# Mixture-of-experts block on one core: gates' DMAs issued by ScalarE, stores and loads by SyncE

## The chip, the core and the metric

The kernel runs on one core of a Trainium2 chip. The metric is the device time of one execution in microseconds (us). Engines are named as on the profile's page: PE (TensorE), DVE (VectorE), ACT (ScalarE), POOL (GpSimd), SP (SyncE). A DMA is issued by an engine's sequencer; on the page SPq and ACTq mark such issues.

## What is computed

```python
x_in   = silu(bn1(einsum('bchw,oc->bohw', x, w1)))        # 256 -> 128 channels
tokens = x_in as [32*80*80, 128]
probs  = softmax(tokens @ router_w.T + router_b)           # 4 experts
wd     = the two largest of probs, divided by their sum, at their experts; 0 elsewhere
ye     = silu(ebn(einsum('nc,eoc->neo', tokens, ew[:, :, :, 1, 1])))
out    = silu(bn3(einsum('neo,ne->no', ye, wd) @ w3.T))    # 128 -> 256 channels
return out + x
```

x is 32 x 256 x 80 x 80 in float32 (210 MB in, 210 MB out).

## The kernel before

The 204,800 pixels are cut into 400 chunks of 512. A chunk is one column block for every matmul: x arrives as 128 partitions x 2 x 512. Every product is made in three matmuls, from a high and a low part of both operands. The engines are programmed one by one, each with its own list of instructions, and meet through semaphores only. Each engine runs a `step(s)` for s from -10 to 404, in which it works on several chunks at different stages (`high_x(s + 10)`, `token_silu(s + 8)`, `expert_silu(s, 2)`, `output_silu(s - 2, 0)` on ScalarE, and so on); the order within a step is written out by hand. Inner buffers are small: one PSUM bank for each expert's result (`ps_y`), for the tokens and for the output.

The gates are made for a pair of chunks at a time. PE's router product gives logits; VectorE transposes them, GpSimd, VectorE and ScalarE rank them and compute the weights; VectorE's `turn_gates` transposes the weights into `weight_T` (semaphore `gates_turned`). Then two kinds of DMA follow:

- the *row write* (`gates_to_rows`, one a pair, L299): `weight_T` of 16 KB goes to `gates_dram` in device memory. It waits for `gates_turned` and for the broadcasts of the pair that used the same slot (`gates_in`); its end counts up `gates_out`.
- the *broadcast* (`gates_to_all`, one a chunk, L307): one row of 8 KB is read by all 128 partitions into `gates`, 1 MB in all. It waits for `gates_out` of its pair and for the last product of the chunk four before, whose slot of `gates` it takes (`product_made[3]`); its end counts up `gates_in`, for which VectorE's first product of the chunk (`mul(n, 0)`, L657) waits.

Beside them each chunk has one load of x (L272, into a ring of 16 chunks) and one store of the output (L499, from a ring of 5 chunks), each 512 KB. Both wait for `res_added`, GpSimd's addition of x (`residual`, L417). Where a chunk crosses from one image to the next, 16 times, load and store are two DMAs of 256 KB.

Before the change ScalarE issues the store of chunk s - 4 in the middle of step s, and SyncE issues everything else, in an order that three numbers set:

```python
ROWS_AT = 5.00   # row write of pair n at n - 5.00
ALL_AT = 3.90    # broadcast of n at n - 3.90
LOAD_AT = 3.20   # load of chunk n + 16 at n + 3.20
```

What ScalarE's other instructions of the steady loop are: `out_ring` L508 output SiLU, `mix_hi` L491 copy, `flip` L467 and `tanh_gap` L475 (small, once a pair), `ps_tok` L450 SiLU of the tokens, `ps_y` L481 SiLU of an expert, `tok_hi` L459 copy, `x_hi` L444 copy of x.

Of the kernel before, what the change touches and what calls it, by code (L numbers as in the profile page):

```python
# [5 lines left out]
P = 128  # L6
# [29 lines left out]
FOLD_LATE_AT = -6  # L36


ROWS_AT = 5.00
ALL_AT = 3.90  # L40
LOAD_AT = 3.20

EARLY_CHUNKS = 4

# [3 lines left out]
def moe_conv_kernel(  # L48
# [41 lines left out]
    with ctx:  # L90
# [176 lines left out]
        @block.sync  # L267
        def _(sp):
            def load(n):
                for image, off, at, wide in parts_of(n):  # L270
                    at += n % X_CHUNKS * CHUNK
                    sp.dma_start(x_ring[:, :, at:at + wide], x_v[image, :, :, off:off + wide])\  # L272
                        .then_inc(x_loaded[n % X_CHUNKS], 16)

            load(0)
            with nc.allow_non_contiguous_dma(reason="batch norm parameters, once"):
                for dst, bn1, ebn, bn3 in ((bn_v, bn1_v, ebn_v, bn3_v), (bn_g, bn1_g, ebn_g, bn3_g),
                                           (bn_b, bn1_b, ebn_b, bn3_b), (bn_m, bn1_m, ebn_m, bn3_m)):
                    sp.dma_start(dst[:, 0:1], bn1.rearrange("(p a) -> p a", a=1)).then_inc(params_in, 16)
                    sp.dma_start(dst[:, 1:1 + E], ebn.rearrange("e p -> p e")).then_inc(params_in, 16)  # L280
                    sp.dma_start(dst[:, 1 + E:NBN], bn3.rearrange("(j p) -> p j", p=P)).then_inc(params_in, 16)
            sp.dma_start(rb[:, :], router_b.rearrange("(a e) -> a e", a=1).to_broadcast([P, E])).then_inc(params_in, 16)
            sp.dma_start(w1_raw[:, :], w1).then_inc(params_in, 16)
            sp.dma_start(rw_raw[:, :], router_w).then_inc(params_in, 16)

            def next_load(n):

                if n + X_CHUNKS < n_chunks:
                    sp.wait_ge(res_added, n + 1)
                    load(n + X_CHUNKS)  # L290

            def gates_to_rows(n):

                slot = n // 2 % PAIR_SLOTS
                sp.wait_ge(gates_turned, pair(n) + 1)
                if n >= 2 * PAIR_SLOTS:
                    for m in (n - 2 * PAIR_SLOTS, n - 2 * PAIR_SLOTS + 1):
                        sp.wait_ge(gates_in[m % GATE_SLOTS], 16 * (m // GATE_SLOTS + 1))
                sp.dma_start(gates_dram[slot].rearrange("n b e c -> (n b e) c"), weight_T[:, slot]).then_inc(gates_out, 16)  # L299

            def gates_to_all(n):

                sp.wait_ge(gates_out, 16 * (n // 2 + 1))
                if n >= GATE_SLOTS:
                    sp.wait_ge(product_made[E - 1], n - GATE_SLOTS + 1)
                row = gates_dram[n // 2 % PAIR_SLOTS, n % 2].rearrange("b e c -> (b e c)").rearrange("(a c) -> a c", a=1)
                sp.dma_start(gates[:, n % GATE_SLOTS].rearrange("p b e c -> p (b e c)"),  # L307
                             row.to_broadcast([P, E * CHUNK])).then_inc(gates_in[n % GATE_SLOTS], 16)


            for n in range(1, X_CHUNKS):
                if n == EARLY_CHUNKS:
                    sp.dma_start(ew_raw[:, :, :], ew_v).then_inc(late_weights_in, 16)
                    sp.dma_start(w3_raw[:, :, :], w3_v).then_inc(late_weights_in, 16)
                load(n)

            by_step = []
            for n in range(n_chunks):
                by_step += [(n + LOAD_AT, next_load, n)]
            for n in range(0, n_chunks, 2):  # L320
                by_step += [(n - ROWS_AT, gates_to_rows, n), (n - ALL_AT, gates_to_all, n),
                            (n + 1 - ALL_AT, gates_to_all, n + 1)]
            for _, issue, k in sorted(by_step, key=lambda at: at[0]):
                issue(k)

            for n in range(n_chunks - OUT_CHUNKS, n_chunks):
                sp.wait_ge(out_stored[n % OUT_CHUNKS], moved(n, OUT_CHUNKS))
# [105 lines left out]
        @block.scalar  # L433
        def _(act):
            act.wait_ge(bn_step, 1)
            nc.scalar.activation(bn_root[:, :], bn_t[:, :], ACT.Sqrt).then_inc(root_made, 1)

            def high_x(n):

                if exists(n):  # L440
                    act.wait_ge(x_loaded[n % X_CHUNKS], moved(n, X_CHUNKS))
                    if n >= 2:
                        act.wait_ge(conv_done, n - 1)
                    nc.scalar.activation(x_hi[:, n % 2], x_ring[:, :, x_place(n)], ACT.Copy).then_inc(x_hi_made, 1)  # L444

            def token_silu(n):

                if exists(n):
                    act.wait_ge(conv_done, n + 1)
                    nc.scalar.activation(ps_tok[:, :], ps_tok[:, :], ACT.Silu, bias=shift[:, 0:1]).then_inc(tok_silu, 1)  # L450

            def high_tokens(n):

                if exists(n):
                    act.wait_ge(tok_silu, n + 1)
                    if n >= TOK_SLOTS:
                        for e in range(E):
                            act.wait_ge(expert_done[e], n - TOK_SLOTS + 1)
                    nc.scalar.activation(tok_hi[:, n % TOK_SLOTS], ps_tok[:, :], ACT.Copy).then_inc(tok_hi_made, 1)  # L459

            def flips(n):

                if starts_pair(n):
                    act.wait_ge(rank_made, pair(n) + 1)
                    if n >= 2:
                        act.wait_ge(sign_made, pair(n))
                    nc.scalar.activation(flip[:, :, :], rank, ACT.Copy, bias=1.0, scale=-2.0).then_inc(flip_made, 1)  # L467

            def gap_tanh(n):

                if starts_pair(n):
                    act.wait_ge(gap_made, pair(n) + 1)
                    if n >= 2:
                        act.wait_ge(sign_turned, pair(n))
                    nc.scalar.activation(tanh_gap[:, :], gap[:, :], ACT.Tanh).then_inc(tanh_made, 1)  # L475

            def expert_silu(n, e):

                if exists(n):
                    act.wait_ge(expert_done[e], n + 1)  # L480
                    nc.scalar.activation(ps_y[:, e], ps_y[:, e], ACT.Silu, bias=shift[:, 1 + e:2 + e])\  # L481
                        .then_inc(y_made[e], 1)

            def high_mix(n):

                if exists(n):
                    act.wait_ge(sum_made[E - 1], n + 1)
                    if n >= 2:
                        for j in range(CO):
                            act.wait_ge(out_done[j], n - 1)  # L490
                    nc.scalar.activation(mix_hi[:, n % 2], ps_y[:, E - 1], ACT.Copy).then_inc(mix_hi_made, 1)  # L491

            def store(n):

                if exists(n):
                    act.wait_ge(res_added, n + 1)
                    for image, off, at, wide in parts_of(n):
                        at += n % OUT_CHUNKS * CHUNK
                        act.dma_start(out_v[image, :, :, off:off + wide], out_ring[:, :, at:at + wide])\  # L499
                            .then_inc(out_stored[n % OUT_CHUNKS], 16)  # L500

            def output_silu(n, j):

                if exists(n):
                    act.wait_ge(out_done[j], n + 1)
                    if n >= OUT_CHUNKS:
                        act.wait_ge(out_stored[n % OUT_CHUNKS], moved(n - OUT_CHUNKS, OUT_CHUNKS))
                    nc.scalar.activation(out_ring[:, j, out_place(n)], ps_out[:, :], ACT.Silu,  # L508
                                         bias=shift[:, 1 + E + j:2 + E + j]).then_inc(out_silu[j], 1)

            def step(s):
                output_silu(s - 2, 0)
                high_mix(s - 1)
                flips(s + 5)
                token_silu(s + 8)
                expert_silu(s, 2)
                high_tokens(s + 8)
                store(s - 4)
                output_silu(s - 2, 1)
                expert_silu(s + 1, 0)  # L520
                expert_silu(s, 3)
                high_x(s + 10)
                gap_tanh(s + 5)
                expert_silu(s + 1, 1)

            run_steps(step)
# [298 lines left out]
```

## Time and profile before

| | us |
|---|---|
| median of 3 runs | 2488.29 (2487.68 to 2491.3) |
| the profiled execution | 2490.71 |
| its span | 2489.0 |
| busy: PE, DVE, ACT | 2443.4, 2435.0, 2435.5 |
| busy: POOL | 2256.1 |
| moved by DMA | 847.69 MB, mean 341 GB/s |

Busy time is the time in which an engine has at least one instruction under way; on ACT the instructions overlap, so a steady loop is read from the distance between starts, not from the durations. TensorE's granted clock is 0.999 of full speed over the span. A DMA's landing is counted from its issue to its last semaphore update. The issues of DMAs aren't counted as busy time of the engine that makes them.

### The profile page before, as it was taken

How to read it: one execution, taken by the hardware profiler on the slowest of the kernel's cores; microseconds unless marked ns; L12 is line 12 of the kernel's file. 1: busy time of each engine (PE TensorE's matmuls, PEld its weight loads, DVE VectorE, ACT ScalarE, POOL GpSimd, SP SyncE). 2: the span in 40 equal slices, each digit the busy share in tenths (PEclk: the TensorE clock that was granted, in tenths of full speed). 3: DMA queues.
4: the chain of work that ended last, by engine and by line, in shares of the span. 5: the costliest groups of instructions: out<-in, count | busy, mean ns of one | idle time of the engine just before them, and what ended most of it. 6: DMA issues, size and time to landing. Idle time of an engine off the chain costs nothing.

```text
span 2489.0 us, 44108 instructions
## 1 busy us (share of the span) xinstructions
PE 2443.4 (98%) x11209; PEld 1965.2 (79%) x11209; DVE 2435.0 (98%) x4837; ACT 2435.5 (98%) x4403; POOL 2256.1 (91%) x2210
## 2 busy tenths in 40 slices
PE   4999999999999999999999999999999999999997
PEld 3788888888888888888888788888888888888885
DVE  4999999999999999999999999999999999999998
ACT  4999999999999999999999999999999999999997
POOL 4899999999999999999999999999999999999995
PEclk9999999999999999999999999999999999999999
DMA  6799999999999999999999999999999999999996
GB/s 231 285 345 350 351 349 349 346 343 348 349 353 350 347 350 346 344 349 350 350 347 353 345 344 350 344 351 354 346 346 352 344 349 346 346 356 345 347 334 238
DMA packets 317827, 847.69 MB, mean 341 GB/s; under 512 B 52484, under 2 KB 69256, under 8 KB 266376
## 3 DMA queue, kind: packets, MB, share of 16 engines
q1 hardware_dynamic: 204424, 635.13, 72.7%
q10 hardware_dynamic: 113152, 209.74, 22.3%
q8 instruction: 93, 1.52, 0.2%
q14 instruction: 158, 1.29, 0.1%
HBM read 631.79 MB, written 212.99 MB: 339 GB/s over the span
## 4 chain that ended last, share of the span: by engine, by line
PE 89%; DVE 6%; issue 3%; ACT 1%; SPq 0%; DMA 0%; POOLq 0%; ACTq 0%; DVEq 0%
PE ps_y L734 40%; PE ps_out L734 22%; PE ps_tok L734 20%; PE ps_logits L759 3%; PE ps_logits L757 3%; DVE ps_y L657 2%; DVE acc L671 2%; DVE tok_lo L646 1%; DVE acc L657 1%; ACT ps_y L481 0%; DVE mix_lo L677 0%; DVE turned_logits L596 0%; ACT tok_hi L459 0%; ACT out_ring L508 0%; ACT ps_tok L450 0%
## 5 line engine op out<-in xcount | busy, mean ns | idle before, releaser
L481 ACT ACTIVATE ps_y<-ps_y,shift 128x512 f32<-128x512 f32 x1600 | 1320.4, 901 | 4.5 <-PE ps_y L734 4.1
L409 POOL TENSOR_TENSOR x_lo<-x_ring,x_hi 128x1024 fp32r<-128x1024 f32 x400 | 962.6, 2407 | 21.4 <-ACT x_hi L444 21.4
L417 POOL TENSOR_TENSOR out_ring<-out_ring,x_ring 128x1024 f32<-128x1024 f32 x400 | 963.2, 2408 | 16.3 <-ACT out_ring L508 16.3
L657 DVE TENSOR_TENSOR ps_y<-ps_y,gates 128x512 f32<-128x512 f32 x1200 | 830.7, 692 | 2.1 <-ACT ps_y L481 2.0
L508 ACT ACTIVATE out_ring<-ps_out,shift 128x512 f32<-128x512 f32 x800 | 747.5, 934 | 4.2 <-PE ps_out L734 2.6
L734 PE MATMUL ps_y<-tok_hi,wT_hi 128*128 128x512 f32 x1600 | 627.6, 392 | 2.8 <-DVE mix_lo L677 2.5
L734 PE MATMUL ps_y<-tok_hi,wT_lo 128*128 128x512 f32 x1600 | 624.7, 390 | 0.0
L734 PE MATMUL ps_y<-tok_lo,wT_hi 128*128 128x512 f32 x1600 | 623.1, 389 | 0.0
L671 DVE TENSOR_TENSOR acc<-ps_y,acc 128x512 f32<-128x512 f32 x800 | 542.4, 678 | 0.7 <-issue 0.5
L444 ACT ACTIVATE x_hi<-x_ring 128x1024 fp32r<-128x1024 f32 x400 | 511.8, 1280 | 0.6 <-DMA x_ring<-in_x_dram 0.6
L450 ACT ACTIVATE ps_tok<-ps_tok,shift 128x512 f32<-128x512 f32 x400 | 364.2, 910 | 21.9 <-PE ps_tok L734 21.9
L734 PEld LDWEIGHTS ps_y<-tok_lo,wT_hi 128*128 128x128 f32 x1600 | 300.4, 188 | 65.6
L734 PEld LDWEIGHTS ps_y<-tok_hi,wT_hi 128*128 128x128 f32 x1600 | 300.9, 188 | 57.7 <-DVE mix_lo L677 6.5
L459 ACT ACTIVATE tok_hi<-ps_tok 128x512 fp32r<-128x512 f32 x400 | 346.0, 865 | 0.2
L734 PE MATMUL ps_out<-mix_hi,wT_hi 128*128 128x512 f32 x800 | 335.2, 419 | 5.1 <-ACT out_ring L508 3.4
L734 PEld LDWEIGHTS ps_y<-tok_hi,wT_lo 128*128 128x128 f32 x1600 | 301.2, 188 | 46.8
L491 ACT ACTIVATE mix_hi<-ps_y 128x512 fp32r<-128x512 f32 x400 | 333.0, 833 | 3.6 <-DVE ps_y L671 3.6
L734 PE MATMUL ps_tok<-x_hi,wT_hi 128*128 128x512 f32 x800 | 314.1, 393 | 11.2 <-DVE tok_lo L646 10.6
L734 PE MATMUL ps_out<-mix_lo,wT_hi 128*128 128x512 f32 x800 | 313.7, 392 | 0.0
L734 PE MATMUL ps_tok<-x_lo,wT_hi 128*128 128x512 f32 x800 | 313.2, 391 | 0.0
L734 PE MATMUL ps_tok<-x_hi,wT_lo 128*128 128x512 f32 x800 | 313.1, 391 | 0.0
L734 PE MATMUL ps_out<-mix_hi,wT_lo 128*128 128x512 f32 x800 | 313.0, 391 | 0.0
(63 smaller groups left out, 3605.5 us busy)
## 6 DMA issues: line engine op xcount, KB each, us to landing
gates<-gates_dram SPq DMA_DIRECT2D x400, 1024.0 KB, 7.0
x_ring<-in_x_dram SPq DMA_DIRECT2D x384, 512.0 KB, 8.4
out_dram<-out_ring ACTq DMA_DIRECT2D x384, 512.0 KB, 7.7
x_ring<-in_x_dram SPq DMA_DIRECT2D x32, 256.0 KB, 7.5
out_dram<-out_ring ACTq DMA_DIRECT2D x32, 256.0 KB, 6.9
gates_dram<-weight_T SPq DMA_DIRECT2D x200, 16.0 KB, 2.7
out_ring<-in_L_conv_ew_dram SPq DMA_DIRECT2D x1, 2304.0 KB, 10.8
w_raw<-in_L_conv_w_dram SPq DMA_DIRECT2D x2, 128.0 KB, 11.2
```

The costliest lines, as they stand in the source:

```text
L409: nc.gpsimd.tensor_tensor(x_lo[:, n % 2], x_ring[:, :, x_place(n)], x_hi[:, n % 2].bitcast(F32), ALU.subtract).then_inc(x_lo_made, 1)
L417: nc.gpsimd.tensor_tensor(out_ring[:, :, out_place(n)], out_ring[:, :, out_place(n)], x_ring[:, :, x_place(n)], ALU.add).then_inc(res_adde ...
L444: nc.scalar.activation(x_hi[:, n % 2], x_ring[:, :, x_place(n)], ACT.Copy).then_inc(x_hi_made, 1)
L450: nc.scalar.activation(ps_tok[:, :], ps_tok[:, :], ACT.Silu, bias=shift[:, 0:1]).then_inc(tok_silu, 1)
L459: nc.scalar.activation(tok_hi[:, n % TOK_SLOTS], ps_tok[:, :], ACT.Copy).then_inc(tok_hi_made, 1)
L481: nc.scalar.activation(ps_y[:, e], ps_y[:, e], ACT.Silu, bias=shift[:, 1 + e:2 + e])\
L491: nc.scalar.activation(mix_hi[:, n % 2], ps_y[:, E - 1], ACT.Copy).then_inc(mix_hi_made, 1)
L508: nc.scalar.activation(out_ring[:, j, out_place(n)], ps_out[:, :], ACT.Silu, bias=shift[:, 1 + E + j:2 + E + j]).then_inc(out_silu[j], 1)
L657: nc.vector.tensor_tensor(where.rearrange("p (b c) -> p b c", c=BLOCK), ps_y[:, e].rearrange("p (b c) -> p b c", c=BLOCK), gates[:, n % GA ...
L671: nc.vector.tensor_tensor(where, ps_y[:, e], acc[:, e - 1], ALU.add).then_inc(sum_made[e], 1)
L734: last = nc.tensor.matmul(where, w, v, start=(t == 0), stop=(t == len(terms) - 1))
L757: nc.tensor.matmul(ps_logits[:, 0:HALF], router_both[:, weights], tok_hi[:, n % TOK_SLOTS, tokens], start=(q == 0), stop=False)
```

## The change

The row writes and the broadcasts go from SyncE's list to ScalarE's, and the stores from ScalarE's to SyncE's. The three numbers that set SyncE's order go; SyncE issues, chunk by chunk, the store of n and the load of n + 16. ScalarE's step begins with the broadcast of chunk s + 2 and, where s + 3 begins a pair, the row write of that pair. The waits in front of each DMA are the same, now made by the other engine.

```diff
@@ SyncE
-            def gates_to_rows(n):
-                slot = n // 2 % PAIR_SLOTS
-                sp.wait_ge(gates_turned, pair(n) + 1)
-                if n >= 2 * PAIR_SLOTS:
-                    for m in (n - 2 * PAIR_SLOTS, n - 2 * PAIR_SLOTS + 1):
-                        sp.wait_ge(gates_in[m % GATE_SLOTS], 16 * (m // GATE_SLOTS + 1))
-                sp.dma_start(gates_dram[slot]..., weight_T[:, slot]).then_inc(gates_out, 16)
-            def gates_to_all(n):
-                sp.wait_ge(gates_out, 16 * (n // 2 + 1))
-                if n >= GATE_SLOTS:
-                    sp.wait_ge(product_made[E - 1], n - GATE_SLOTS + 1)
-                ...
-                sp.dma_start(gates[:, n % GATE_SLOTS]..., row.to_broadcast([P, E * CHUNK])).then_inc(gates_in[...], 16)
+            def store(n):
+                if exists(n):
+                    sp.wait_ge(res_added, n + 1)
+                    for image, off, at, wide in parts_of(n):
+                        at += n % OUT_CHUNKS * CHUNK
+                        sp.dma_start(out_v[...], out_ring[...]).then_inc(out_stored[n % OUT_CHUNKS], 16)
...
-            by_step = []
             for n in range(n_chunks):
-                by_step += [(n + LOAD_AT, next_load, n)]
-            for n in range(0, n_chunks, 2):
-                by_step += [(n - ROWS_AT, gates_to_rows, n), (n - ALL_AT, gates_to_all, n),
-                            (n + 1 - ALL_AT, gates_to_all, n + 1)]
-            for _, issue, k in sorted(by_step, key=lambda at: at[0]):
-                issue(k)
+                store(n)
+                next_load(n)
@@ ScalarE
-            def store(n):
...
+            def gates_to_rows(n):
+                if not starts_pair(n):
+                    return
...
+                act.dma_start(gates_dram[slot]..., weight_T[:, slot]).then_inc(gates_out, 16)
+            def gates_to_all(n):
+                if not exists(n):
+                    return
+                act.wait_ge(gates_out, 16 * (n // 2 + 1))
...
             def step(s):
+                gates_to_all(s + 2)
+                gates_to_rows(s + 3)
                 output_silu(s - 2, 0)
                 high_mix(s - 1)
                 flips(s + 5)
                 token_silu(s + 8)
                 expert_silu(s, 2)
                 high_tokens(s + 8)
-                store(s - 4)
                 output_silu(s - 2, 1)
```

SyncE's list in the steady loop, two chunks, before (`gates<-gates_dram` is a broadcast, `gates_dram<-weight_T` a row write):

```order
L299 DMA gates_dram<-weight_T 128x32 [waits gates_in1,gates_in0,gates_turned]
L307 DMA gates<-gates_dram 128x2048 [waits product_made3,gates_out]
L272 DMA x_ring<-in_x_dram 128x2x512 [waits res_added]
L307 DMA gates<-gates_dram 128x2048 [waits product_made3,gates_out]
L272 DMA x_ring<-in_x_dram 128x2x512 [waits res_added]
```

In each pair the row write stands ahead of the first broadcast. ScalarE's list before, from the middle of a step on to the head of the next (L481 to L508 with L508 of the next step in sight):

```order
L459 ACTIVATE tok_hi<-ps_tok 128x512 [waits expert_done2,expert_done1,expert_done3,expert_done0,tok_silu]
L499 DMA out_0_dram<-out_ring 128x2x512 [waits res_added]
L508 ACTIVATE out_ring<-ps_out,shift 128x512 [waits out_stored4,out_done1]
L481 ACTIVATE ps_y<-ps_y,shift 128x512 [waits expert_done0]
L481 ACTIVATE ps_y<-ps_y,shift 128x512 [waits expert_done3]
L444 ACTIVATE x_hi<-x_ring 128x1024 [waits conv_done,x_loaded9]
L475 ACTIVATE tanh_gap<-gap 128x8 [waits sign_turned,gap_made]
L481 ACTIVATE ps_y<-ps_y,shift 128x512 [waits expert_done1]
L508 ACTIVATE out_ring<-ps_out,shift 128x512 [waits out_stored0,out_done0]
```

The store stands between the copy L459 and the second output SiLU. ScalarE's list now, at the heads of an odd step and of the even step behind it (L504 is the output SiLU, L463 the expert's, L494 the broadcast, L484 the row write; the rest of the odd step stands between the two pieces):

```order
L463 ACTIVATE ps_y<-ps_y,shift 128x512 [waits expert_done1]
L494 DMA gates<-gates_dram 128x2048 [waits product_made3,gates_out]
L484 DMA gates_dram<-weight_T 128x32 [waits gates_in3,gates_in2,gates_turned]
L504 ACTIVATE out_ring<-ps_out,shift 128x512 [waits out_stored4,out_done0]
L473 ACTIVATE mix_hi<-ps_y 128x512 [waits out_done1,out_done0,sum_made3]
```

```order
L457 ACTIVATE tanh_gap<-gap 128x8 [waits sign_turned,gap_made]
L463 ACTIVATE ps_y<-ps_y,shift 128x512 [waits expert_done1]
L494 DMA gates<-gates_dram 128x2048 [waits product_made3,gates_out]
L504 ACTIVATE out_ring<-ps_out,shift 128x512 [waits out_stored0,out_done0]
```

The row write has moved behind a broadcast, and the next broadcast, which waits for `gates_out`, stands in ScalarE's own list one step later. SyncE's list now:

```order
L295 DMA out_0_dram<-out_ring 128x2x512 [waits res_added]
L269 DMA x_ring<-in_x_dram 128x2x512 [waits res_added]
```

Store and load alternate, and both wait for the same addition.

## Rows read from the trace of the kernel before

**Rows 1.** The page: busy times (1), DMA queues (3), issues with landing (6)
```profile
PE 2443.4 (98%) x11209; PEld 1965.2 (79%) x11209; DVE 2435.0 (98%) x4837; ACT 2435.5 (98%) x4403; POOL 2256.1 (91%) x2210
...
q1 hardware_dynamic: 204424, 635.13, 72.7%
q10 hardware_dynamic: 113152, 209.74, 22.3%
...
out_dram<-out_ring ACTq DMA_DIRECT2D x384, 512.0 KB, 7.7
...
gates_dram<-weight_T SPq DMA_DIRECT2D x200, 16.0 KB, 2.7
```

**Rows 2.** ScalarE's timeline: start us, duration us, engine, line, instruction
```profile
1200.54 0.39 ACTq L499 DMA_DIRECT2D out_dram<-out_ring  x1
...
1203.97 0.86 ACT L481 ACTIVATE ps_y<-ps_y,shift 128x512 f32<-128x512 f32 x1
1204.54 0.90 ACT L508 ACTIVATE out_ring<-ps_out,shift 128x512 f32<-128x512 f32 x1
...
1206.60 0.38 ACTq L499 DMA_DIRECT2D out_dram<-out_ring  x1
1206.80 0.86 ACT L459 ACTIVATE tok_hi<-ps_tok 128x512 fp32r<-128x512 f32 x1
1207.28 0.96 ACT L508 ACTIVATE out_ring<-ps_out,shift 128x512 f32<-128x512 f32 x1
...
1209.00 1.34 ACT L444 ACTIVATE x_hi<-x_ring 128x1024 fp32r<-128x1024 f32 x1
...
1210.61 0.98 ACT L508 ACTIVATE out_ring<-ps_out,shift 128x512 f32<-128x512 f32 x1
...
1212.67 0.38 ACTq L499 DMA_DIRECT2D out_dram<-out_ring  x1
```

**Rows 3.** Waits, 300 to 2400 us: waiting line, releaser, us, times, longest
```profile
ACT out_ring L508 <- issue: 0.8, 3, 0.4
```

**Rows 4.** ScalarE's timeline at two chunks with two stores
```profile
1218.92 0.86 ACT L459 ACTIVATE tok_hi<-ps_tok 128x512 fp32r<-128x512 f32 x1
1219.14 0.49 ACTq L499 DMA_DIRECT2D out_dram<-out_ring  x1
1219.73 0.69 ACT L508 ACTIVATE out_ring<-ps_out,shift 128x512 f32<-128x512 f32 x1
...
1370.53 0.92 ACT L459 ACTIVATE tok_hi<-ps_tok 128x512 fp32r<-128x512 f32 x1
...
1371.85 0.69 ACT L508 ACTIVATE out_ring<-ps_out,shift 128x512 f32<-128x512 f32 x1 [0.40 <-issue]
```

**Rows 5.** Windows from one double store to the next: bounds, length, busy (instructions)
```profile
1218.73:1370.39 151.66, 151.62 (x702) 122.45 (x701) 151.19 (x301) 151.66 (x276) 141.05 (x139) 1.00 0.97 352
1370.39:1522.50 152.11, 151.85 (x704) 122.56 (x703) 151.24 (x301) 151.71 (x276) 140.64 (x138) 1.00 0.98 343
```

**Rows 6.** SyncE's timeline
```profile
1200.04 0.32 SPq L299 DMA_DIRECT2D gates_dram<-weight_T  x1
1200.45 0.39 SPq L307 DMA_DIRECT2D gates<-gates_dram  x1
...
1204.11 0.32 SPq L307 DMA_DIRECT2D gates<-gates_dram  x1
1205.76 0.38 SPq L272 DMA_DIRECT2D x_ring<-in_x_dram  x1
```

**Rows 7.** Landing: all broadcasts; the one of 45.5 us; all loads of x
```profile
DMA to landing us min/median/max: 4.5/7.0/11.0
...
DMA to landing us min/median/max: 4.8/4.8/4.8
...
DMA to landing us min/median/max: 3.7/8.3/13.0
```

**Rows 8.** VectorE's timeline: the first product of a chunk
```profile
1204.94 0.68 DVE L657 TENSOR_TENSOR acc<-ps_y,gates 128x512 f32<-128x512 f32 x1
```

More of the change, by code:

```diff
@@ L36 @@
 FOLD_LATE_AT = -6
-ROWS_AT = 5.00
-ALL_AT = 3.90
-LOAD_AT = 3.20
 EARLY_CHUNKS = 4
@@ L290, in next_load @@
                     load(n + X_CHUNKS)
-            def gates_to_rows(n):
-                slot = n // 2 % PAIR_SLOTS
-                sp.wait_ge(gates_turned, pair(n) + 1)
-                if n >= 2 * PAIR_SLOTS:
-                    for m in (n - 2 * PAIR_SLOTS, n - 2 * PAIR_SLOTS + 1):
-                        sp.wait_ge(gates_in[m % GATE_SLOTS], 16 * (m // GATE_SLOTS + 1))
-                sp.dma_start(gates_dram[slot].rearrange("n b e c -> (n b e) c"), weight_T[:, slot]).then_inc(gates_out, 16)
-            def gates_to_all(n):
-                sp.wait_ge(gates_out, 16 * (n // 2 + 1))
-                if n >= GATE_SLOTS:
-                    sp.wait_ge(product_made[E - 1], n - GATE_SLOTS + 1)
-                row = gates_dram[n // 2 % PAIR_SLOTS, n % 2].rearrange("b e c -> (b e c)").rearrange("(a c) -> a c", a=1)
-                sp.dma_start(gates[:, n % GATE_SLOTS].rearrange("p b e c -> p (b e c)"),
-                             row.to_broadcast([P, E * CHUNK])).then_inc(gates_in[n % GATE_SLOTS], 16)
+            def store(n):
[3 more added lines that the diff above has]
+                        at += n % OUT_CHUNKS * CHUNK
+                        sp.dma_start(out_v[image, :, :, off:off + wide], out_ring[:, :, at:at + wide])\
+                            .then_inc(out_stored[n % OUT_CHUNKS], 16)
             for n in range(1, X_CHUNKS):
@@ L491, in high_mix @@
                     nc.scalar.activation(mix_hi[:, n % 2], ps_y[:, E - 1], ACT.Copy).then_inc(mix_hi_made, 1)
-            def store(n):
[L495 to L500, printed above, removed]
+            def gates_to_rows(n):
+                if not starts_pair(n):
+                    return
+                slot = n // 2 % PAIR_SLOTS
+                act.wait_ge(gates_turned, pair(n) + 1)
+                if n >= 2 * PAIR_SLOTS:
+                    for m in (n - 2 * PAIR_SLOTS, n - 2 * PAIR_SLOTS + 1):
+                        act.wait_ge(gates_in[m % GATE_SLOTS], 16 * (m // GATE_SLOTS + 1))
+                act.dma_start(gates_dram[slot].rearrange("n b e c -> (n b e) c"), weight_T[:, slot]).then_inc(gates_out, 16)
+            def gates_to_all(n):
+                if not exists(n):
+                    return
+                act.wait_ge(gates_out, 16 * (n // 2 + 1))
+                if n >= GATE_SLOTS:
+                    act.wait_ge(product_made[E - 1], n - GATE_SLOTS + 1)
+                row = gates_dram[n // 2 % PAIR_SLOTS, n % 2].rearrange("b e c -> (b e c)").rearrange("(a c) -> a c", a=1)
+                act.dma_start(gates[:, n % GATE_SLOTS].rearrange("p b e c -> p (b e c)"),
+                             row.to_broadcast([P, E * CHUNK])).then_inc(gates_in[n % GATE_SLOTS], 16)
             def output_silu(n, j):
```

## The prediction

> **What bounds the kernel now.** I read the page's busy times and DMA part first, then ScalarE's timeline over one pair of chunks, then the places where ScalarE issues two DMAs in a row, then SyncE's timeline and the landing times.
>
> PE, VectorE and ScalarE are each busy 98% of the span and POOL 91% [rows 1], so no engine has room to give. The DMA engines are nearly full too: the queue that SyncE fills (q1) takes 72.7% of them and ScalarE's (q10) 22.3% [rows 1].
>
> The steady loop is a strict rhythm. ScalarE's output SiLU (L508) at the head of a step starts at 1204.54 and at 1210.61 [rows 2]: 6.07 us for a chunk, with no idle time marked on any of the rows. From 300 to 2400 us the only wait of ScalarE that is listed comes to 0.8 us [rows 3]. So what holds ScalarE's sequencer up moves the end, once the work already handed to the engine is used up.
>
> How much that is can be read off. Where a chunk crosses from one image to the next, ScalarE issues two stores in a row. In two such places L508 starts 0.81 us (1218.92 to 1219.73) and 1.32 us (1370.53 to 1371.85) behind L459 [rows 4], where it is 0.48 us elsewhere (1206.80 to 1207.28, with one store issued at 1206.60) [rows 2]. The 25 steps from one such place to the next (two images) take 151.66 us where the delay is the small one, and 152.11 us with the large one [rows 5]; 12.5 pairs at 12.13 us (two stores a pair apart, 1200.54 and 1212.67 [rows 2]) would be 151.63. So a delay of 0.33 us costs 0.03 to 0.07 us and one of 0.84 us costs about 0.5. I read this as: **some 0.33 us of delay at ScalarE's sequencer is free, the rest counts in full.** One store in a step is free.
>
> **The change, part by part.** Three things move: 400 stores go from ScalarE's queue to SyncE's, 200 row writes and 400 broadcasts from SyncE's to ScalarE's, and the waits go with them.
>
> *Stores removed from ScalarE.* One in a step was free. Sixteen double stores disappear: some 0.05 us each, and 0.46 us in the stretch that took longer [rows 5], -1.3 us in all. On SyncE a store waits for the residual, as the load of x behind it does: both are issued as soon as it is done. The load's data is used three steps after its issue, some 15.4 us (issue at 1205.76 [rows 6]; the x_hi copy two steps behind the one at 1209.00 starts at 1209.00 + 2 x 6.07 = 1221.1 [rows 2]), against a landing of 13.0 us at most [rows 7]. A slot of the output ring has 17.0 us until the output SiLU of five chunks later (1210.61 + 2 x 6.07 = 1222.8 [rows 2]), against 7.7 us for a store [rows 1]. I cost both at nothing; if loads were to land 2.4 us later than the worst of now, ScalarE would wait for x.
>
> *The DMA issues on ScalarE.* In an even step there is now one DMA at the start of the step instead of one in its middle: nothing. In an odd step there are two, broadcast and row write, between L481 and L508. That is the double store again, with a start gap that may grow from 0.57 by some 0.3 us. Bounds are 0 (it stays under the free 0.33) and 0.07 us a pair (what the double store costs at most), 0 to 14 us in all; I take the lower middle, 5 us, since the SyncE rows show both issues as the shorter ones (0.32 and 0.39 us [rows 6] against 0.38 us for a store [rows 2]).
>
> *The waits.* The row write waits for the transposed gates, ready before SyncE's row write of 1200.04 [rows 6], almost 4 us before its place near 1203.8, and for broadcasts issued two steps (12.1 us) earlier, which land in 11.0 us at most [rows 7]: nothing. The broadcast of a chunk is issued about 13 us ahead of its first product (1203.8, and VectorE's L657 at 1204.94 + 12.13 [rows 8]), against 11.0 us at most: nothing. What is left is the broadcast's wait for the row write (gates_out), and here is the step on which this prediction rests. **Before, a row write goes out just ahead of a broadcast** (1200.04 and 1200.45) and the broadcast that needs it follows 4.1 us after, at 1204.11 [rows 6]; the row write lands in 2.7 us [rows 1], and if it doesn't, SyncE waits and nobody else. **Now the row write stands behind a broadcast of 1 MB in the same queue**, and the next broadcast, one step later, stops ScalarE with everything behind it until the row write has landed.
>
> The budget: a DMA's row starts some 0.15 us before the ScalarE row that precedes it in the program (1206.60 before 1206.80 [rows 2]), so the first broadcast goes out near 1203.97 - 0.15 = 1203.8. The output SiLU of the next step starts at 1210.61 today. It would start about 0.45 us after the row write's landing: 0.32 us for the broadcast's issue [rows 6] and 0.1 us up to the next instruction (a second store is issued from 1219.14 for 0.49 us, and L508 starts at 1219.73 [rows 4]). With 0.33 us free, the row write has to land by 1210.61 + 0.33 - 0.45 = 1210.5, **6.65 us after the broadcast's issue**. The need: the broadcast by itself landed in 4.8 us on an idle machine, the median under load is 7.0, the longest 11.0 [rows 7]; in the medians of even chunks there is a wait behind a load, which goes. The row write adds from nothing (its packets hide between the last ones of the broadcast) to its own 2.7 us [rows 1]; I take 0.3 us, nearer the low end, since it is 16 KB that is already queued. So it lands 5.1 to 7.3 us after the broadcast's issue, against 6.65: 0 to 0.65 us too late. I take the middle, **0.3 us a pair, 200 x 0.3 = 60 us**. The ends: nothing, if it lands like the idle one; 7.0 + 2.7 - 6.65 = 3.05 us a pair, 610 us, if both medians simply add.
>
> The Trainium skill, in "DMA: Bandwidth & Descriptors", section "Two DMAs through the same engine are not ordered", says that within one queue of one DMA engine descriptors start in order. By that the row write's packets stand behind the broadcast's, which is the case counted here; if they could overtake, the wait and the 60 us would be gone.
>
> *Start.* While the pipeline fills, the steps are shorter and the broadcast of chunk 2 meets the wait earlier: 0 to 5 us, I take 2. The end of the kernel has the same last residual and the same last store: nothing.
>
> Sum on the profiled execution, 2490.7 us (span 2489.0): 2490.7 + 60 + 5 + 2 - 1.3 = 2556.4. The median of the runs is 2.4 us below that execution, so **2554 us**.
>
> **The rivals.** *(1) The queue doesn't matter, no change.* The Trainium skill, same page, section "Issuing engines are not separate DMA queues", states that DMAs of all issuers run on the same 16 engines and that the issuer only changes who spends the issue time; by that rule nothing but issue time moves. As a mechanism of this kernel: ScalarE exchanges one issue a step for one and a half, all inside the free 0.33 us, and the row write lands like the idle broadcast, 4.8 + 0.3 = 5.1 us, 1.5 us before its time. For it: in the new order nothing is queued ahead of the odd broadcast on its own queue, and SyncE's store and load come some 2 us later (1205.76 [rows 6]). Against it: the DMA engines are 95% taken [rows 1], and an excess of 0.03 us a pair on average suffices to be measured. It gives 2486 to 2493 us.
>
> *(2) The full queue, much slower.* Store and load together now compete with the broadcast from the other queue, and landings grow to the median plus half of the row write's 2.7 us: 8.35 us, 1.7 us late, 200 x 1.7 = 340 us, so 2830 us; from 0.65 us a pair on (2624 us) I count this case. For it: some broadcasts land in up to 11.0 us already [rows 7], and the row write has no way around them. Against it: it is self-limiting, since while ScalarE waits no new transfers are asked for.
>
> *(3) Faster.* ScalarE's sequencer spends 0.38 us a step on the store, between two instructions only 0.48 us apart (1206.60, and 1206.80 to 1207.28); the new issues stand where the distance is 0.57 us (1203.97 to 1204.54) [rows 2]. If each store costs today what the second of two costs, 0.05 us, and the new place hides its issues, 400 x 0.05 = 20 us come back: 2468 us. Against it: the distance of 0.48 us is that of a copy, which is shorter than a SiLU, and no idle time is marked at the store. It decides only if the row write is in time in nearly every pair: 0.1 us a pair of waiting takes the gain away.
>
> **How the numbers follow.** A difference of 0.2% (5 us) is about what a measurement of this kernel can tell from none. The forecast (some wait in most pairs, 5 to 130 us more) gets 0.62, rival 1 0.22, rival 2 0.10, rival 3 0.06. So slower 0.72, same 0.22, faster 0.06. The range has to hold 8 in 10: forecast and rival 1, from 2486 to 2620 us (0.65 us a pair), which leaves out 0.16.
>
> **What the profile would show.** If right: ScalarE's output SiLU (now L504) idle behind the gates' row write, once a pair, 0.1 to 0.7 us; odd steps as long as before; the pair's period 12.4 to 12.8 us; the row write landing in some 6 us after its issue instead of 2.7; the DMA share lower than 95%. The wait for the row write is wrong if the row write lands in under 5 us; the issue cost is wrong if odd steps are over 0.1 us longer. A wait of x_hi for a load, or of VectorE for the gates, would mean that a cost taken as nothing was not.

## The result and the profile after

The changed kernel takes 2581.15 us (median of 4 runs, 2574.4 to 2586.51) against 2488.07 us before: 1.037 times the time, 95% interval 1.0356 to 1.0384, or 93 us more. The forecast was 66 us more, by a wait of ScalarE for the row write.

The page of the changed kernel: busy times, queues, the chain that ended last by engine and by line, one costly group, and the DMA issues.

```profile
PE 2447.8 (95%) x11209; PEld 1972.1 (76%) x11209; DVE 2435.4 (94%) x4837; ACT 2441.6 (94%) x4403; POOL 2254.0 (87%) x2210
...
q10 hardware_dynamic: 86400, 422.75, 45.9%
q1 hardware_dynamic: 231176, 422.12, 45.0%
...
PE 44%; ACT 22%; DMA 20%; issue 8%; ACTq 3%; DVE 2%; SPq 0%; POOLq 0%; DVEq 0%
...
L504 ACT ACTIVATE out_ring<-ps_out,shift 128x512 f32<-128x512 f32 x800 | 651.3, 814 | 90.7 <-DMA gates_dram<-weight_T 80.6
...
gates<-gates_dram ACTq DMA_DIRECT2D x400, 1024.0 KB, 6.7
...
gates_dram<-weight_T ACTq DMA_DIRECT2D x200, 16.0 KB, 6.8
```

The engines do the work that they did before [rows 1], in a longer span. The output SiLU at the head of a step now has 90.7 us of idle time in front of it, 80.6 us of them ended by the row write. The row write lands in 6.8 us where it took 2.7 [rows 1], and DMA, which has no share in the chain of before, has 20% here. What the row write's own view says of its landing and of who waited:

```profile
L484 ACTq DMA_DIRECT2D gates_dram<-weight_T x200: 326/368/1496, 44.3 to 2545.3; - x100
...
  ACT out_ring L504: 80.6, 75
DMA to landing us min/median/max: 1.5/6.8/9.1
```

Idle time is put down to the row write in 75 of the 200 pairs, 1.07 us on average. ScalarE's timeline shows both kinds of pair. In the pair that begins at 1206.11 the row write is in time, and in the one of 1230.33 it is not:

```profile
1206.11 0.33 ACTq L494 DMA_DIRECT2D gates<-gates_dram  x1
1206.55 0.37 ACTq L484 DMA_DIRECT2D gates_dram<-weight_T  x1
1206.94 0.81 ACT L463 ACTIVATE ps_y<-ps_y,shift 128x512 f32<-128x512 f32 x1
...
1212.08 0.33 ACTq L494 DMA_DIRECT2D gates<-gates_dram  x1
...
1213.00 0.90 ACT L463 ACTIVATE ps_y<-ps_y,shift 128x512 f32<-128x512 f32 x1
1213.57 0.94 ACT L504 ACTIVATE out_ring<-ps_out,shift 128x512 f32<-128x512 f32 x1
...
1225.66 0.96 ACT L504 ACTIVATE out_ring<-ps_out,shift 128x512 f32<-128x512 f32 x1
...
1230.33 0.33 ACTq L494 DMA_DIRECT2D gates<-gates_dram  x1
1230.77 0.37 ACTq L484 DMA_DIRECT2D gates_dram<-weight_T  x1
...
1237.19 0.94 ACT L463 ACTIVATE ps_y<-ps_y,shift 128x512 f32<-128x512 f32 x1
1238.44 0.33 ACTq L494 DMA_DIRECT2D gates<-gates_dram  x1
1238.87 0.69 ACT L504 ACTIVATE out_ring<-ps_out,shift 128x512 f32<-128x512 f32 x1 [0.74 <-DMA gates_dram<-weight_T]
```

The first row write landed 5.1 us after its issue, the second about 7.6. The second broadcast could go out at 1212.08 in the first pair, 6.0 us after the first one; in the second pair it went out 8.1 us after it (1230.33 to 1238.44), and the output SiLU came 1.68 us behind L463 instead of 0.57, which is 1.11 us late. The pair that ends with it is longer by as much: 13.21 us from the L504 of 1225.66, where the pair before, without a wait, took 12.09 (1213.57 to 1225.66). Only 0.74 of the 1.11 us are marked as idle.

Some waits for the row write stand under another name. From 300 to 2400 us, 5.4 us of L504's idle time, in 18 places, are put down to "issue". Here is one of them; the row write landed 7.1 us after its issue, just when the broadcast went out:

```profile
1839.47 0.42 ACTq L484 DMA_DIRECT2D gates_dram<-weight_T  x1
...
1846.57 0.33 ACTq L494 DMA_DIRECT2D gates<-gates_dram  x1
1847.00 0.69 ACT L504 ACTIVATE out_ring<-ps_out,shift 128x512 f32<-128x512 f32 x1 [0.19 <-issue]
```

Where the time of the row write goes is seen in the DMA queues (q1 is SyncE's, q10 ScalarE's). Three windows of the changed kernel, 1207 to 1207.5, 1209 to 1210 and 1210 to 1211 us (packets, then each queue's packets, MB and share of the 16 engines):

```profile
DMA packets 99, 0.20 MB, mean 406 GB/s; under 512 B 0, under 2 KB 0, under 8 KB 99
...
q1 hardware_dynamic: 99, 0.20, 104.0%
...
DMA packets 53, 0.43 MB, mean 434 GB/s; under 512 B 0, under 2 KB 0, under 8 KB 0
...
q10 hardware_dynamic: 53, 0.43, 102.8%
...
DMA packets 281, 0.33 MB, mean 333 GB/s; under 512 B 150, under 2 KB 150, under 8 KB 273
...
q10 hardware_dynamic: 158, 0.08, 28.7%
```

Broadcast and row write were issued at 1206.11 and 1206.55. From 1207 to 1207.5 SyncE's queue alone is worked through, with store and load that were issued before 1202. The broadcast follows, and the row write's small packets come last: 150 packets under 512 B from 1210 to 1211. (The first row write of the kernel, alone in its window, is 144 such packets.)

In the pair of 1230.33 the small packets are spread out. The windows 1234 to 1235 and 1237 to 1238 us:

```profile
DMA packets 162, 0.33 MB, mean 329 GB/s; under 512 B 71, under 2 KB 71, under 8 KB 140
...
DMA packets 184, 0.31 MB, mean 314 GB/s; under 512 B 54, under 2 KB 54, under 8 KB 177
...
q1 hardware_dynamic: 132, 0.25, 65.1%
q10 hardware_dynamic: 52, 0.06, 16.9%
```

Many went through from 1234 to 1235, 3.2 to 4.2 us after the issue, about as early as in the pair in time (3.5 to 4.5 us). But more of them came three microseconds later, while the two queues together took only 82% of the DMA engines. So in this pair the row write was late by its last packets, which ran behind the others. What holds such packets up isn't shown.

### The profile page after: what moved, and what is told of

Same layout as the page of the kernel before. It is cut to its first block, busy times and chain, and to the rows that moved or that the text cites. A ratio compares the mean times of both kernels' runs of the same rounds, so it can differ in the third digit from the quotient of the medians.

```text
span 2584.8 us, 44108 instructions
## 1 busy us (share of the span) xinstructions
PE 2447.8 (95%) x11209; PEld 1972.1 (76%) x11209; DVE 2435.4 (94%) x4837; ACT 2441.6 (94%) x4403; POOL 2254.0 (87%) x2210
## 4 chain that ended last, share of the span: by engine, by line
PE 44%; ACT 22%; DMA 20%; issue 8%; ACTq 3%; DVE 2%; SPq 0%; POOLq 0%; DVEq 0%
PE ps_y L731 20%; DMA gates_dram<-weight_T 20%; PE ps_out L731 11%; PE ps_tok L731 9%; ACT ps_y L463 6%; ACT out_ring L504 6%; ACT tok_hi L441 4%; ACT mix_hi L473 2%; ACT x_hi L426 2%; PE ps_logits L756 2%; PE ps_logits L754 2%; ACTq L494 2%; ACT ps_tok L432 2%; ACT tanh_gap L457 1%; ACTq L484 1%
## 5 line engine op out<-in xcount | busy, mean ns | idle before, releaser
L463 ACT ACTIVATE ps_y<-ps_y,shift 128x512 f32<-128x512 f32 x1600 | 1197.2, 805 | 10.6 <-PE ps_y L731 10.0
L504 ACT ACTIVATE out_ring<-ps_out,shift 128x512 f32<-128x512 f32 x800 | 651.3, 814 | 90.7 <-DMA gates_dram<-weight_T 80.6
L426 ACT ACTIVATE x_hi<-x_ring 128x1024 fp32r<-128x1024 f32 x400 | 484.2, 1211 | 0.4 <-DMA x_ring<-in_x_dram 0.4
L674 DVE TENSOR_TENSOR mix_lo<-ps_y,mix_hi 128x512 fp32r<-128x512 f32 x400 | 274.2, 686 | 90.1 <-ACT mix_hi L473 89.2
L432 ACT ACTIVATE ps_tok<-ps_tok,shift 128x512 f32<-128x512 f32 x400 | 312.9, 782 | 20.7 <-PE ps_tok L731 20.7
L731 PEld LDWEIGHTS ps_out<-mix_hi,wT_hi 128*128 128x128 f32 x800 | 150.0, 187 | 221.1 <-issue 203.0
```

The lines of the kernel that those rows point to most:

```text
L674: nc.vector.tensor_tensor(mix_lo[:, n % 2], ps_y[:, E - 1], mix_hi[:, n % 2].bitcast(F32), ALU.subtract).then_inc(mix_lo_made, 1)
L731: last = nc.tensor.matmul(where, w, v, start=(t == 0), stop=(t == len(terms) - 1))
```

## The experiments

Each was timed in turns with the kernel before. Ratios are to that kernel. In runs 2, 5 and 9 only the even broadcast waits for `gates_out`, as the odd one follows it in the same list.

**1. The row write first.** The changed kernel with two lines exchanged:

```diff
             def step(s):
-                gates_to_all(s + 2)
                 gates_to_rows(s + 3)
+                gates_to_all(s + 2)
```

> The two calls at the head of ScalarE's step change places: the row write is issued ahead of the odd broadcast, all else as in the changed kernel. Theory A (the row write lands late because it stands behind 1 MB in its queue): it lands in 2.5 to 3.5 us instead of 6.8, no wait of the output SiLU for gates_dram is left, time 2480 to 2500 us. Theory B (the two issues in a row on ScalarE are what costs): both issues are still there, so the time stays near 2575 to 2585 us. Theory C (store and load issued together on SyncE fill the DMA engines and every landing gets later): the row write lands somewhat earlier but waits remain, 2530 us or more.

2485.61 us, ratio 0.9987 (0.9978 to 0.9996). The whole loss is gone, and the two issues in a row are still there: theory B falls, and C with it, since store and load are still issued together. The row write lands in 4.6 us (5.8 at most), which is more than the 2.5 to 3.5 us expected, but less than the time that is left.

```profile
L484 ACTq DMA_DIRECT2D gates_dram<-weight_T x200: 326/326/335, 44.0 to 2446.3; - x100
...
DMA to landing us min/median/max: 1.4/4.6/5.8
```

**2. The row write on SyncE.** `gates_to_rows` goes back to SyncE's list. There it needs an order towards ScalarE's wait for the pair before, which I took from the landing of that pair's broadcast:

```diff
@@ SyncE
+                if n >= 2:
+                    for m in range(max(0, n - 2 * PAIR_SLOTS), n - 1):
+                        sp.wait_ge(gates_in[m % GATE_SLOTS], 16 * (m // GATE_SLOTS + 1))
...
+            for n in range(-7, n_chunks):
+                gates_to_rows(n + 7)
+                if n >= 0:
+                    store(n)
+                    next_load(n)
@@ ScalarE
-                gates_to_rows(s + 3)
```

> The row write alone goes back to SyncE's queue, ahead of a store and a load; broadcasts stay on ScalarE, in its own list, and still wait there for the row write. Theory A: another queue is as good as another order, no wait left, 2480 to 2500 us. Theory B: one issue instead of two in odd steps, so the same 2480 to 2500 us (told apart from A by the run with the row write first). Theory C: little change, 2540 us or more. If the DMA engines worked through what was issued in order of issue over both queues, the row write would still not be late, since it is now issued about 5 us before it is needed ahead of the store.

2576.2 us, 1.0357 (1.0336 to 1.0377): as slow as the changed kernel. Theories A and B both expected 2480 to 2500 us. Here my first form of theory A failed: another queue is not enough. Because of the wait for the landing, the row write goes out after the odd broadcast (1203.76 on ScalarE):

```profile
1205.10 0.33 SPq L313 DMA_DIRECT2D gates_dram<-weight_T  x1
1206.40 0.38 SPq L295 DMA_DIRECT2D out_dram<-out_ring  x1
```

and it was worked through behind the broadcast, although SyncE's queue had little left in front of it: store and load of 1198.69 and 1199.12, which took 57.6% of the engines from 1205 to 1206. The windows 1206 to 1207 and 1208 to 1209 us:

```profile
q10 hardware_dynamic: 47, 0.39, 92.7%
q1 hardware_dynamic: 5, 0.01, 2.2%
...
DMA packets 300, 0.38 MB, mean 379 GB/s; under 512 B 121, under 2 KB 121, under 8 KB 300
...
q1 hardware_dynamic: 294, 0.38, 103.0%
q10 hardware_dynamic: 6, 0.00, 0.3%
```

From 1206 to 1207 SyncE's queue takes 2.2% of the engines while the broadcast runs; 121 of the small packets come between 1208 and 1209, three microseconds after the issue. The last ones took longer still: it landed 6.6 us after its issue. 71 waits are marked, 74.5 us in all.

**3. The row write half a step earlier,** still on ScalarE's queue:

```diff
-                gates_to_rows(s + 3)
...
                 expert_silu(s, 3)
+                gates_to_rows(s + 4)
                 high_x(s + 10)
```

> The row write stays on ScalarE's queue but is issued ahead of the x_hi copy of the step before, more than a microsecond before the odd broadcast, as soon as the gates are transposed. Theory A: the row write is ahead of the odd broadcast, no wait for it, 2480 to 2500 us. Theory C: waits remain, 2530 us or more. If the transposed gates are not ready there, ScalarE would wait for VectorE instead, and the time would be above that of the row write first.

2485.69 us, 0.9987 (0.9978 to 0.9996): the same as with the row write first. From 300 to 2400 us no wait of ScalarE is listed. A second way to the same end.

**4. The store back on ScalarE.** `store(s - 4)` stands in the middle of ScalarE's step again and leaves SyncE's list; the gates' DMAs stay as the change has them.

```diff
@@ SyncE
-                store(n)
                 next_load(n)
@@ ScalarE
                 high_tokens(s + 8)
+                store(s - 4)
                 output_silu(s - 2, 1)
```

> The store goes back to the middle of ScalarE's step, the gates' DMAs stay as in the changed kernel (broadcast, then row write). Theory A: the row write still stands behind the broadcast, and now a store of 512 KB can stand ahead of the next broadcast in the same queue as well: waits of the same size or larger, 2575 to 2650 us. Theory C: store and load are no longer issued together on one queue, most of the loss goes, 2500 to 2540 us.

2619.22 us, 1.0525 (1.05 to 1.055), as theory A had it and not C. 77 waits for the row write take 103.7 us. Theory C had expected 2500 to 2540 us. Moving the stores to SyncE is thus not where the change loses.

**5. The row write on SyncE, earlier.** As 2, with the wait for the landing replaced by one that is over sooner:

```diff
+                if n >= 6:
+                    sp.wait_ge(out_silu[0], n - 5)
                 if n >= 2:
-                    for m in range(max(0, n - 2 * PAIR_SLOTS), n - 1):
+                    for m in range(max(0, n - 2 * PAIR_SLOTS), n - 1 if n < 6 else n - 2):
```

> As the run with the row write on SyncE, but its wait is for an output SiLU of ScalarE in place of a landing, so that it can be issued as soon as the gates are transposed: ahead of the odd broadcast in time, on the other queue. In the run before it was issued 1.3 us behind that broadcast, on the other queue, and was late all the same. Theory A2 (what counts is whether the row write is issued before or behind the broadcast, on whatever queue): no wait left, 2480 to 2495 us. Rival (SyncE's queue, with store and load on it, is what makes it late): 2540 us or more.

2577.31 us, 1.0369 (1.0344 to 1.0394): A2 missed too. The row write was issued at 1201.10, well ahead of the odd broadcast (1204.69), right behind SyncE's load (and a store ahead of that):

```profile
1199.84 0.47 SPq L269 DMA_DIRECT2D x_ring<-in_x_dram  x1
1201.10 0.33 SPq L315 DMA_DIRECT2D gates_dram<-weight_T  x1
```

The row writes needed longer than in any other run, as their own view shows:

```profile
DMA to landing us min/median/max: 1.5/9.6/14.3
```

I had counted only the odd broadcast as something to be ahead of. Now it stood behind a store, a load and the even broadcast (issued at 1199.85), 2 MB in all, and the next even broadcast went out at 1210.69, so it had 9.6 us, as much as the median of its landing. That led to the third form of the theory (A3 in the expectations): what counts is all that was issued before it and isn't done, on either queue, against the time that is left.

**6. Half as much in front.** The changed kernel with the odd broadcast cut in two, the row write between the halves:

```diff
-                gates_to_all(s + 2)
+                gates_to_all(s + 2, 0)
                 gates_to_rows(s + 3)
+                gates_to_all(s + 2, 1)
...
+                wide = E * CHUNK if n % 2 == 0 else E * CHUNK // 2
+                at = part * wide
```

> The changed kernel with one size changed: the odd broadcast is cut in two of 512 KB, and the row write stands between them, so that half as much is in front of it. Theory A (time of what is ahead): the row write lands some 1.2 to 2 us sooner than the 6.8 us of the changed kernel, most of the wait goes, and a third issue in odd steps costs 0 to 0.3 us a pair: 2485 to 2530 us. Rival (any broadcast ahead of it makes it late, whatever its size, or the number of issues is what costs): 2575 us or more.

2502.49 us, 1.0055 (1.0043 to 1.0068). The row write lands in 5.3 us instead of 6.8, and two waits for it are left, 2.2 us in all. Of the remaining 14 us most go with the issues: the listed waits of L507 (the output SiLU here) from 300 to 2400 us are

```profile
ACT out_ring L507 <- issue: 10.5, 19, 1.0
...
ACT out_ring L507 <- DMA gates_dram<-weight_T: 0.7, 1, 0.7
```

So size counts, and a third issue in a row has a small price.

**7. What a second issue costs.** The kernel before, each store as two of half the size:

```diff
+                        for k in range(CO):
+                            act.dma_start(out_v[image, :, k, off:off + wide], out_ring[:, k, at:at + wide])\
+                                .then_inc(out_stored[n % OUT_CHUNKS], 16)
```

> The kernel before, with each store issued as two of half the size (one for each half of the output channels): the second issue in a row on ScalarE by itself, in every step. My term for it (0.03 to 0.07 us each, 0.33 us being free): 2500 to 2517 us. If a second issue is free: 2486 to 2490 us. If the issues are what the change costs (theory B, 0.48 us a pair, so 0.48 us for each second issue): 2680 us.

2545.31 us, 1.0227 (1.0213 to 1.0241): 57 us for 400 second issues, 0.14 us each, twice the upper end of my price and well under theory B's. The usual case is as cheap as I read it (two issues in 0.82 us, no idle time marked behind them); in some steps the issue itself is held up:

```profile
L500 ACTq DMA_DIRECT2D out_dram<-out_ring x832: 337/450/1813, 82.9 to 2540.7; - x167
```

A price read off two places and two stretches missed that tail.

**8. Only the stores moved.** The kernel before with its stores on SyncE, ahead of the loads.

```diff
-                by_step += [(n + LOAD_AT, next_load, n)]
+                by_step += [(n + LOAD_AT - 0.01, store, n), (n + LOAD_AT, next_load, n)]
```

> The kernel before with the stores alone moved to SyncE, just ahead of the loads; the gates' DMAs stay where they were. Theory A: no loss, and the sixteen double stores are gone from ScalarE, 2484 to 2489 us. Theory C (store and load issued together on one queue): a part of the loss shows here, over 2495 us. If the gain of 3 us that the run with the row write first had comes from the stores, it is seen here too, about 2485.5 us.

2492.72 us, 1.0014 (1.0005 to 1.0023). Slightly slower, not faster, so the small gain of runs 1 and 3 isn't to be had by this alone. With all DMAs on one queue the loads land in 11.3 us, and x_hi waits for them (8.9 us in 21 waits, in the profiled execution, which at 2500.27 us is the slowest of the 11): the cover of 2.4 us that I had left for the loads is used up here, not in the changed kernel. The row write needs 8.2 us, and this harms little, as SyncE waits for it.

**9. The row write on SyncE ahead of store and load.** As 5, one place earlier in the list:

```diff
-            for n in range(-7, n_chunks):
-                gates_to_rows(n + 7)
+            for n in range(-8, n_chunks):
+                gates_to_rows(n + 8)
```

> As the run with the row write early on SyncE (2577 us), but in SyncE's list it stands ahead of the store and load that it followed there. Theory A3 (DMAs are worked through about in the order of their issue, over both queues, so what counts is all that was issued before the row write and not yet done, against the time that is left until ScalarE asks): now 1 MB of store and load no longer stands ahead of it, it is needed only some 9 us later, no wait left, 2480 to 2495 us. Rival (SyncE's queue is slow beside broadcasts on the other): a part of the wait stays, over 2520 us.

2489.94 us, 0.9991 (0.9982 to 1.0). The loss is gone with the 1 MB that no longer stands in front; landing 4.6 us, no wait. The rival (SyncE's queue as such is slow beside broadcasts) falls with it.

**10. The late landing left, the time for it lengthened.** The changed kernel, row write directly behind the odd broadcast, the even broadcast issued in mid-step:

```diff
             def step(s):
-                gates_to_all(s + 2)
+                if s % 2 == 1:
+                    gates_to_all(s + 2)
                 gates_to_rows(s + 3)
...
                 high_tokens(s + 8)
+                if s % 2 == 0:
+                    gates_to_all(s + 2)
```

> The changed kernel, with the row write still directly behind the odd broadcast; the even broadcast alone, the one that waits for it, is issued 2.4 us later, in the middle of the step where the store once stood. Theory A3: the row write still needs 6 us or more to land, as in the changed kernel, but now that much time is there: few waits, 2483 to 2500 us. Rival (a row write directly behind a broadcast slows the transfers as such, or two issues in a row cost): the loss stays, 2560 us or more.

2489.42 us, 0.9994 (0.9985 to 1.0003). The row write lands later than ever in the changed order, and one wait is left:

```profile
L484 ACTq DMA_DIRECT2D gates_dram<-weight_T x200: 326/388/1463, 43.9 to 2447.2; - x100
...
  ACT out_ring L504: 1.9, 1
DMA to landing us min/median/max: 1.5/8.0/10.0
```

A late landing by itself costs nothing; only the wait in ScalarE's list does. The two issues at the head of odd steps are here as well, at no measurable price.

**11. Broadcast and row write together, two steps ahead.** Both calls moved in front of the x_hi copy, the row write for `s + 4`:

```diff
-                gates_to_all(s + 2)
-                gates_to_rows(s + 3)
...
                 expert_silu(s, 3)
+                gates_to_all(s + 2)
+                gates_to_rows(s + 4)
                 high_x(s + 10)
```

> Broadcast and row write are again issued back to back on ScalarE, ahead of the x_hi copy, but the row write is the one for the broadcast two steps later. Theory A3: 1 MB ahead and a late landing harm nothing with 12 us to go: no wait for gates_dram, 2480 to 2495 us. Rival: as in the run before, 2560 us or more.

2740.22 us, 1.1 (1.0985 to 1.1015): far outside what I expected, and the slowest of all. I had overlooked the row write's own wait. It may overwrite its slot only when the broadcast of chunk n - 3 has landed, and with the row write a step earlier that broadcast was issued only one step before:

```profile
1202.70 0.33 ACTq L494 DMA_DIRECT2D gates<-gates_dram  x1
...
1208.87 0.33 ACTq L494 DMA_DIRECT2D gates<-gates_dram  x1
...
1210.90 0.33 ACTq L484 DMA_DIRECT2D gates_dram<-weight_T  x1
1211.33 1.06 ACT L426 ACTIVATE x_hi<-x_ring 128x1024 fp32r<-128x1024 f32 x1 [1.65 <-DMA gates<-gates_dram]
```

The broadcast of 1202.70 landed 8.1 us later, 1210.8, and ScalarE stood until then. Such waits are marked in 86 places, 112.0 us. Another 91.2 us in 47 places, at the same copy, are put down to PE's `ps_tok`; in each of them the row write had been issued 0.43 us ahead of the copy, as at 1210.90, so I take them for the same wait. It is the same loss at another semaphore, so the run says nothing against A3, but it doesn't test it as meant either; run 10 does.

## Why the prediction was right, and where its numbers were off

*What bounds the kernel, and that ScalarE's sequencer must not wait:* held. Runs 1, 3, 9 and 10 take the wait away in four ways (order, earlier issue, less in front, more time) and all end within 0.2% of the kernel before; run 11 adds a wait and pays 250 us.

*The wait for the row write:* this step held, and its size was low. Forecast 0.3 us a pair, 60 us; measured 80.6 us of marked idle time at L504 in the span, 0.40 us a pair. It has to make up nearly all of the 93 us, since run 1 has every other part of the change and loses nothing. By an estimate it does: in a pair that waits some 0.3 us more are lost than marked (next paragraph but one), and 80.6 + 75 x 0.3 is 103 us, against 101.1 between the spans of this execution (2584.8) and of run 1's (2483.7).

That 60 us came so near owes something to luck, as two of its terms were off and partly cancelled. The landing: 6.8 us behind its issue, 7.2 behind the broadcast's, the upper end of my 5.1 to 7.3; I took the middle. The budget: I let the broadcast go out 0.15 us before L463; in fact it goes out 0.83 us before (1206.11 and 1206.94). So by my rule the row write had until 1213.57 + 0.33 - 0.45 = 1213.45, 7.3 us after the broadcast's issue and not 6.65. The median of the need lies just inside the budget: with both numbers right, my working by a typical pair would have given no wait at all, the result of rival 1. It had no term for the scatter from pair to pair, and the scatter is what costs. That is also where the forecast was wrong in kind: not some wait in most pairs, 0.1 to 0.7 us each and a period of 12.4 to 12.8 us, but 75 marked waits of 1.07 us in 200 pairs, with 12.09 us for a pair without one and 13.21 in the pair shown.

*The free 0.33 us:* didn't hold at this place. In the pair of 1230.33 the output SiLU came 1.11 us late and the pair took 1.12 us longer (13.21 against 12.09). The 0.37 us that aren't marked as idle were lost too. In the pair that ends at 1847.00 (12.53 us from the L504 of 1834.47) the delay behind L463 was 0.54 us (1845.89 to 1847.00, against 0.57), and 0.44 us were lost: about 0.1 us was free. I had read the 0.33 us off double stores in the middle of a step. At the head it is a term too generous, and it made the budget 0.2 us too long.

*The two issues in odd steps:* forecast 5 us; runs 1 and 10 show no cost at this place. As a price for a second issue in general (0.03 to 0.07 us) it was too low, 0.14 us in run 7.

*Stores and loads on SyncE at nothing:* held in the changed kernel, where x_hi waited for a load once, 0.4 us. The removed double stores and whatever else the change saves come to 3 us in runs 1 and 3, against 1.3 forecast; run 8 doesn't show that the stores are its cause, and it stays open. Of the signs I had named, the DMA share did fall, from 95% to 90.9% for the two queues.

*Rival 1, the queue doesn't matter,* was half right, and more so than I gave it. It fell for the time. But the statement of the Trainium skill behind it ("DMA: Bandwidth & Descriptors", section "Issuing engines are not separate DMA queues"), that DMAs of all issuers run on the same 16 engines, agrees with run 2, in which the row write on SyncE's queue did no better. The section adds that they interleave; the windows show little of that, 2.2% for SyncE's queue from 1206 to 1207 in run 2. What changed the time is which sequencer waits, and behind what the row write is issued. The step in my working that the row write is held up by its own queue was too narrow: in run 2 its queue had only the rest of an older store and load in front of it, and it was late all the same.

*Rival 2:* landings didn't grow as it had it; store, load and broadcast all land a little sooner than before (6.3, 7.4 and 6.7 us). *Rival 3* has some truth: without the waits, this arrangement is 0.1% faster in runs 1 and 3 (both 0.9978 to 0.9996), while the intervals of runs 9 and 10 reach 1.

## What to carry to other kernels

A DMA that another DMA waits for should be issued ahead of the large transfers, or with time for all that is in front of it on any queue, and the wait should stand in the list of an engine that has nothing else to do. When a DMA is moved to another engine's list, go through each of its waits and ask how long ago its counterpart is issued there, and compare the time that is left with the scatter of the landing and not with its median. Here one exchange of two lines was worth some 95 us. Time marked as idle can be less than what a wait costs: compare the distance between the same instruction of two rounds, with and without the wait.

## What the runs showed of the hardware that I had not expected

Transfers of the two queues were worked through roughly in the order in which they were issued, over both queues. In the changed kernel SyncE issued a store and a load at 1200.84 and 1201.27, behind ScalarE's broadcast of 1200.15. From 1203 to 1204 only the broadcast moves, and SyncE's queue nothing:

```profile
q10 hardware_dynamic: 31, 0.25, 109.1%
```

In the other direction, a row write alone in SyncE's queue waited for ScalarE's broadcast (q1 2.2% from 1206 to 1207 in run 2). The broadcast of 1206.11 shows less. It moved nothing up to 1207.5, while SyncE's queue took 104.0%, but 0.8 us of these 1.4 pass without a packet on an idle machine as well: the first row write, issued at 44.3, has none before 45.1. I have seen this order in the windows that are shown and a few beside them, in no run made for it. The two queues do overlap at the borders, and single packets come much later than the rest, as in the pair of 1230.33.

ScalarE's sequencer ran ahead of the engine by different amounts. A DMA behind the x_hi copy and an expert's SiLU went out 0.83 us before that SiLU started (1206.11 and 1206.94); a store in the middle of a step, behind the copy tok_hi, went out 0.20 us before that copy in the kernel before (1206.60 and 1206.80). That the longer instruction under way, x_hi, gives the larger lead is my reading of these places and wasn't tested; the store also has a wait of its own, for `res_added`.
